# Attention and routed experts on one core: routed tiles sorted by batch, final norms of seven batches placed among the tiles

## The edit

The routing gives every tile after the first eight a rank by the batch in which its first row lies (route_order, route_table), and the tile list is written in that order. Batch b is then complete once 4b + 11 tiles have been scattered (DONE). For batches 0 to 6, a group of four tiles carries one batch's final norm: SP loads x2 and acc_d of the batch into two buffers, VectorE makes the statistics in the second tile of the group, ScalarE applies the norm in the third, VectorE adds the residual in the fourth, and SP stores the batch. Batch 7 alone is treated after the last tile, in two halves. The loops over tiles have bodies of four tiles where they had two. GpSimd issues the gather of tile i+3 ahead of the scatter of tile i where it came behind it, and the y_out of ScalarE waits for the scatter's own semaphore. The lists ORDER, LAST_ORDER and TAIL are in a new order; END is gone. The diff, cut to its core:

```diff
+ORDER = [("ln1_stats",), ("G", 0), ("ctx",), ("G", 1), ("G", 2), ("H", 0), ("ctx_out",), ("channel_stats",), ("H", 1), ("group_mean",),
...
-TAIL = [("G", 0), ("route_top1", 1), ("route_top2", 1), ("H", 0), ("route_slots",), ("H", 1), ("route_positions",), ("G", 1), ("H", 2),
-         ("D", 0), ("G", 2), ("G", 3), ("one_hots", 0), ("G", 4), ("H", 3), ("H", 4), ("invert", 0), ("G", 5), ("D", 1), ("H", 5),
...
+LAST_ORDER = [("H", 0), ("G", 0), ("route_probs", 0), ("G", 1), ("ctx",), ("H", 1), ("ctx_out",), ("G", 2), ("channel_stats",), ("G", 3),
...
+TAIL = [("G", 0), ("route_top1", 1), ("G", 1), ("route_top2", 1), ("H", 0), ("H", 1), ("route_slots",), ("H", 2), ("G", 2), ("D", 0),
+         ("route_order",), ("G", 3), ("route_positions",), ("route_table",), ("one_hots", 0), ("G", 4), ("D", 1), ("H", 3), ("G", 5),
+         ("invert", 0), ("one_hots", 1), ("H", 4), ("D", 2), ("invert", 1), ("one_hots", 2), ("invert", 2), ("D", 3), ("H", 5),
...
+GROUP = 4
+DONE = [min(GROUP * b + 11, NTILE) for b in range(B)]
...
             sp.wait_ge(prep_lo, NSLOT * NG)
-            for n in range(B):
-                if n == NEAR:
-                    sp.wait_ge(gu_done, FC * (2 * B + NTILE))
-                sp.dma_start(x2_rows[n], batch_rows(x2_d, n)).then_inc(x2_loaded[n], 16)
-            sp.wait_ge(dn_done, FC * (2 * B + NTILE + 1))
-            sp.wait_ge(scattered, 16 * TT * NTILE)
-            for n in range(B):
-                sp.dma_start(y_rows[:, n], batch_rows(acc_d, n)).then_inc(acc_loaded[n], 16)
-            for n in range(B):
-                sp.wait_ge(out_made[n], 1)
-                sp.dma_start(batch_rows(of, n), x2_rows[n]).then_inc(out_stored, 16)
-            sp.wait_ge(out_stored, 16 * B)
+            sp.dma_start(x2_end, batch_rows(x2_d, B - 1)).then_inc(x2_end_loaded, 16)
+            for b in range(B - 1):
+                if b > 0:
+                    sp.wait_ge(out_stored, 16 * b)
+                sp.dma_start(x2_mid, batch_rows(x2_d, b)).then_inc(x2_loaded, 16)
+                sp.wait_ge(scattered, 16 * TT * DONE[b])
+                sp.dma_start(y_mid, batch_rows(acc_d, b)).then_inc(acc_loaded, 16)
+                if b == B - 2:
+                    sp.wait_ge(scattered, 16 * TT * NTILE)
+                    sp.dma_start(y_end, batch_rows(acc_d, B - 1)).then_inc(acc_end_loaded, 16)
+                sp.wait_ge(out_made, b + 1)
+                sp.dma_start(batch_rows(of, b), x2_mid).then_inc(out_stored, 16)
+            for h in range(2):
+                sp.wait_ge(end_made, h + 1)
+                sp.dma_start(batch_rows(of, B - 1)[:, 2 * h:2 * h + 2], x2_end[:, 2 * h:2 * h + 2]).then_inc(out_stored, 16)
+            sp.wait_ge(out_stored, 16 * (B + 1))
...
 
-            def scatter(i, r, ahead=True):
-
+            def scatter(i):
 
                 pool.wait_ge(y_made, (2 * B + i + 3) * TT)
+                wait(pool, scattered, 16 * TT * i)
                 g.tensor_copy(idxc[:, 4:6], idx_s[:, bass.ds(i * TT, TT)]).then_inc(idxs_made, 1)
                 pool.wait_ge(idxs_made, i + 1)
                 passed(pool)
                 for t in range(TT):
                     g.indirect_dma_start(acc_d, bass.IndirectOffsetOnAxis(ap=idxc[:, 4 + t:5 + t], axis=0), ysb[:, t * D:(t + 1) * D], None,
                                          compute_op=ALU.add).then_inc(scattered, 16)
-                if ahead:
-                    gather_x(i + 3, r, False)
-                pool.wait_ge(scattered, 16 * TT * (i + 1))
-                passed(pool)
-                pool.sem_inc(y_added, 1)
+
+            def mid_root(b):
+                pool.wait_ge(cmb_ve, b + 1)
+                g.tensor_tensor(rstd[0][:, :], ve[0][:, :], mhalf[:, :], ALU.pow).then_inc(cmb_rstd, 1)
 
...
             gather_x(2, 0, False)
-            with pool.Fori(0, (NTILE - 3) // 2) as pair:
-                scatter(2 * pair, 1)
-                scatter(2 * pair + 1, 0)
+            for i in range(E + GROUP):
+                gather_x(i + 3, (i + 1) % 2, False)
+                scatter(i)
+            with pool.Fori(0, B - 2) as b:
+                for j in range(GROUP):
+                    i = GROUP * b + E + GROUP + j
+                    gather_x(i + 3, (j + 1) % 2, False)
+                    scatter(i)
+                    if j == 0:
+                        mid_root(b)
             for i in range(NTILE - 3, NTILE):
-                scatter(i, 0, False)
-
-
-            for step in END:
-                kind, n = step
...
-                    if n >= 4:
-                        pool.wait_ge(cmb_norm, n - 3)
-                    g.tensor_tensor(rstd[n % 4][:, :], ve[n % 4][:, :], mhalf[:, :], ALU.pow).then_inc(cmb_rstd, 1)
+                scatter(i)
+                if i == NTILE - 3:
+                    mid_root(B - 2)
+            for h in range(2):
+                pool.wait_ge(cmb_ve, B + h)
+                g.tensor_tensor(rstd[1 + h][:, 0:2], ve[1 + h][:, 0:2], mhalf[:, 0:2], ALU.pow).then_inc(cmb_rstd, 1)
...
                 else:
-                    act.wait_ge(y_added, routed + 1)
+                    wait(act, scattered, 16 * TT * routed)
                     act.wait_ge(yw_made, routed + 1)
...
+            def mid(b, n, c):
+                if b is not None and n == 2 and c >= 2:
+                    if c == 2:
+                        act.wait_ge(cmb_nmr, b + 1)
+                        passed(act)
+                    row = y_mid[:, c - 2, :]
+                    ins = a.activation(row, row, ACT.Identity, bias=cmb_shift[0][:, c - 2:c - 1], scale=rstd[0][:, c - 2:c - 1])
+                    if c == FC - 1:
+                        ins.then_inc(cmb_norm, 1)
+
+            def routed(i, r, slot, before, turn=True, b=None, n=0):
...
+                for c in range(1, FC):
+                    gate_up(t, c, slot)
+                    hidden_hi(t, c - 1)
+                    lay_out(i, c)
+                    mid(b, n, c)
+                    if c == 3:
+                        if before is not None:
+                            if isinstance(i, int) and i == 1:
+                                act.wait_ge(y_stored, 16 * (2 * B + 1))
+                            y_out(t - 1, 1 - r, before, i - 1)
+                        if turn:
+                            turned_x(i + 1, 1 - r)
+
...
+                if kind == "route_order":
+                    pe.wait_ge(order_made, 1)
+                    te.matmul(att_ps[2][:, 0:NCOL], ones[:, :], picked, start=True, stop=True).then_inc(order_spread, 1)
...
-                    rl(v.tensor_tensor_scan(ends, one8, tiles, 0.0, ALU.mult, ALU.add))
-                    rl(v.tensor_tensor(base_, ends, tiles, ALU.subtract))
-                    v.scalar_tensor_tensor(out=extra, in0=ends, scalar=-1.0, in1=rev[:, :], op0=ALU.add, op1=ALU.add)
+                    c3 = r_s.rearrange("p (b t e) -> p b t e", b=B, t=NT)[:, :, NT - 1, :]
+                    rl(v.tensor_scalar(seg_i.rearrange("p (b e) -> p b e", e=E), c3, float(TW - 1), float(TW), ALU.add, ALU.max))
+                    rl(v.tensor_scalar(seg_i, seg_i, 8, None, ALU.logical_shift_right))
+                    rl(v.tensor_copy(seg_n, seg_i))
+                    rl(v.tensor_tensor_scan(ends, one8, seg_n[:, 56:64], 0.0, ALU.mult, ALU.add))
+                    rl(v.tensor_tensor(base_, ends, seg_n[:, 56:64], ALU.subtract))
                     rl(v.tensor_scalar(start, base_, float(TW), None, ALU.mult))
                     rl(v.tensor_tensor(te8(r_x), te8(r_x), start.rearrange("p (o e) -> p o e", o=1).to_broadcast([P, NTB, E]), ALU.add))
+                if kind == "route_order":
+
+                    b8 = base_.rearrange("p (o e) -> p o e", o=1).to_broadcast([P, B, E])
+                    v.tensor_scalar(seg_l[:, 0:E], seg_n[:, 0:E], -1.0, None, ALU.add)
+                    v.tensor_copy(seg_ve[:, 64:128].rearrange("p (b e) -> p b e", e=E), rev[:, :].rearrange("p (o e) -> p o e", o=1).to_broadcast([P, B, E]))
+                    rl(v.tensor_tensor(seg_l[:, E:64], seg_n[:, E:64], seg_n[:, 0:56], ALU.subtract))
+                    rl(v.tensor_tensor_scan(seg_z, ones[:, 0:64], seg_l, 0.0, ALU.mult, ALU.add))
+                    v.tensor_scalar(order[:, 0:1], row_i[:, 0:1], -float(E), None, ALU.add)
+                    rl(v.scalar_tensor_tensor(out=seg_v, in0=seg_n, scalar=-float(E), in1=seg_z, op0=ALU.add, op1=ALU.subtract))
+                    rl(v.tensor_tensor(te8(seg_v), te8(seg_v), b8, ALU.add))
+                    rl(v.tensor_scalar(seg_oh, seg_z, order[:, 0:1], None, ALU.is_le))
+                    rl(v.tensor_reduce(order[:, 1:2], seg_oh, AX.X, ALU.add))
+                    rl(v.tensor_scalar(seg_oh, iota16[:, 0:64], order[:, 1:2], None, ALU.is_equal))
+                    s2 = seg_ve.rearrange("p (a n) -> p a n", a=2)
+                    rl(v.tensor_tensor(s2, s2, seg_oh.rearrange("p (o n) -> p o n", o=1).to_broadcast([P, 2, 64]), ALU.mult))
```

(283 more changed lines are left out.)

35 lines of the change are left out of this document (removed), and 19 rows, old and new, of tables (LAST_ORDER, ORDER, TAIL).

## What the kernel has to compute

```python
x = x + layernorm(attention(layernorm(x)))          # (8, 512, 256)
xf = layernorm(x).reshape(4096, 256)
def ffn(v, gw, uw, dw):
    return silu(v @ gw.T) * (v @ uw.T) @ dw.T
probs = softmax(xf @ gate_w.T)                       # 8 experts
topw, topi = top_k(probs, 2); topw = topw / topw.sum(-1)
y = ffn(xf, shared) + sum(topw_e * ffn(xf, expert_e) over the two chosen e)
out = x + layernorm(y)
```

## Where the time went without the edit

| | before |
|---|---|
| median of 3 runs | 951.48 us (940.33 to 953.48) |
| the profiled execution | 946.63 us |
| span of its trace | 944.9 us |
| busy: PE, DVE, ACT, POOL | 86%, 69%, 50%, 31% of the span |
| HBM traffic | 49.09 MB read, 27.39 MB written |

### Profiler output for the unedited kernel

The page is one execution under the profiler, slowest core; times in us unless marked ns, Lnnn a source line. Parts: engine busy times, 40 slices in busy tenths (PEclk is TensorE's granted clock), DMA queues, the critical chain, the costliest instruction groups (busy, mean ns, idle before and its releaser), DMA issues.

```text
span 944.9 us, 21457 instructions
## 1 busy us (share of the span) xinstructions
PE 814.7 (86%) x6598; PEld 673.5 (71%) x6599; DVE 651.7 (69%) x1692; ACT 476.2 (50%) x1055; POOL 288.4 (31%) x310
## 2 busy tenths in 40 slices
PE   4679999999999998676899999999999999999900
PEld 1457777777767677464788888888888888888800
DVE  4599998989998978894776455555555555545437
ACT  2044645464645456232656555555555555555525
POOL 1001000000010100062245444444444545554333
PEclk9799998999998999797999999999999999999965
DMA  4113333232415041301125233222222222333264
GB/s 189 45 67 119 96 112 127 81 131 76 161 70 184 24 159 61 111 13 46 24 46 168 51 48 51 46 45 45 45 45 45 45 45 45 47 49 45 50 224 178
DMA packets 47048, 76.96 MB, mean 81 GB/s; under 512 B 8256, under 2 KB 38720, under 8 KB 45824
## 3 DMA queue, kind: packets, MB, share of 16 engines
q1 hardware_dynamic: 32016, 55.46, 16.5%
q0 software_dynamic: 14976, 20.78, 13.8%
HBM read 49.09 MB, written 27.39 MB: 81 GB/s over the span
## 4 chain that ended last, share of the span: by engine, by line
PE 46%; DVE 26%; issue 10%; DMA 9%; ACT 4%; POOL 4%; POOLq 1%; ACTq 0%; DVEq 0%; SPq 0%
PE ps L802 27%; PE ps L817 11%; DMA attw<-xn_d,idxc 4%; DVE hf L1079 3%; DVE mx L1108 2%; DVE hT L1089 2%; DMA x_d<-att 2%; POOL acc_d L565 2%; DVE st L1059 2%; PE ps L949 2%; PE ps L884 2%; DVE att L1068 2%; DMA acc_d<-ysb,idxc 2%; ACT att L695 2%; DVE wgu L1139 1%
## 5 line engine op out<-in xcount | busy, mean ns | idle before, releaser
L802 PE MATMUL ps<-xhl,wgu 128*128 128x256 f16 x3630 | 457.1, 277 | 9.4 <-DVE hf L1079 7.7
L802 PEld LDWEIGHTS ps<-xhl,wgu 128*128 (+1 forms) x3630 | 359.5, 100 | 65.3 <-DVE hf L1079 9.0
L1079 DVE SCALAR_TENSOR_TENSOR hf<-ps,sc,silu 128x256 f32<-128x256 f32 x330 | 159.6, 484 | 176.9 <-ACT silu L615 136.4
L817 PE MATMUL ps<-wdn,hT 128*128 (+1 forms) x1870 | 255.8, 273 | 12.6 <-DVE hT L1089 12.4
L615 ACT ACTIVATE silu<-ps,sc 128x256 f32<-128x256 f32 x275 | 130.1, 473 | 238.4 <-PE ps L802 231.9
L817 PEld LDWEIGHTS ps<-wdn,hT 128*128 128x128 f16 x1870 | 181.5, 98 | 40.8 <-DVE hT L1089 11.1
L565 POOL DMA_INDIRECT acc_d<-ysb,idxc x78 | 125.6, 1610 | 44.7 <-POOL idxc L561 31.1
L506 POOL TENSOR_TENSOR rstd<-ve,mhalf 128x4 f32<-128x4 f32 (+1 forms) x32 | 29.8, 930 | 337.6 <-DVE ve L1064 281.2
L629 ACT CAST hT<-hf 128x256 f16<-128x256 f32 x275 | 109.3, 397 | 22.4 <-DVE hf L1079 12.1
L1089 DVE TENSOR_TENSOR hT<-hf,hT 128x256 f16<-128x256 f32 x275 | 115.6, 420 | 1.7
L554 POOL DMA_INDIRECT attw<-xn_d,idxc x78 | 85.6, 1097 | 44.9 <-POOL idxc L550 32.5
(11 more groups left out here) (194 smaller groups left out, 812.5 us busy)
## 6 DMA issues: line engine op xcount, KB each, us to landing
wgu<-in_gu SPq DMA_DIRECT2D x8, 1408.0 KB, 6.2
att<-in_x SPq DMA_DIRECT2D x16, 512.0 KB, 4.1
wdn<-in_dn SPq DMA_DIRECT2D x8, 768.0 KB, 8.3
x_d<-att SPq DMA_DIRECT2D x8, 512.0 KB, 2.9
xn_d<-att SPq DMA_DIRECT2D x8, 512.0 KB, 3.0
acc_d<-ysb SPq DMA_DIRECT2D x16, 256.0 KB, 2.2
wdn<-acc_d SPq DMA_DIRECT2D x8, 512.0 KB, 6.6
att<-x_d SPq DMA_DIRECT2D x5, 512.0 KB, 4.4
```

Of the source, the lines that this page charges most:

```text
L802: ins = te.matmul(o, slot_gu(slot, hw, k, j), x(hx, k), start=(n == 0), stop=(n == len(TERMS) - 1))
L817: ins = te.matmul(y_bank(u, tt), h(hh), slot_dn(slot, c, hw), start=(c == 0 and n == 0 and tt == 0), stop=(c == FC - 1 and n == 1 and tt = ...
L1079: v.scalar_tensor_tensor(out=hf[lo:P, c % 2 * TW:(c % 2 + 1) * TW], in0=up, scalar=scale_of(slot, 1, lo, P), in1=silu[lo:P, c % 2 * TW:(c ...
```

## Timing with the edit

The changed kernel takes 912.26 us (median of 4 runs, 904.66 to 913.65) against 949.84 us for the kernel before (4 runs, one more than were known ahead of the prediction, 940.33 to 953.48).

A forecast was written before the change was run, and what follows sets the result against it. The prediction took GpSimd's root and engines alternating with it to pace the end, PE the tiles, DVE the routing. 951.5 - 23 - 2.5 + 4 gave 930, set to 927 us as the profiled run lay under the median; range 914 to 940 us.

The forecast's parts named there:

- The end: Serial stretch after the last scatter, 36 us for eight batches: one batch of about 13 us stays, 23 us go.
- the path of one batch: After the last scatter: load 3.6 us, statistics 2, root 1 to 2, norm 1.5, half addition 0.6, store 3; about 13.
- The earlier gather: At the first tiles, PE busy 17.3 of 20 us: removes part of the idle time, 2 to 3 us gained.
- The norms among the tiles: Seven norms in the tiles, each adding about 4 us of DVE and 2.4 of ACT to four tiles: 2 us cost.
- The fear that DVE would stand in each group for a transfer: In tile groups: DVE waits for batch loads, 2 us a group; with lists and routing costing 10 us, about 952 us.
- The routing: Routing stretch bound by DVE (54.2 of 60 us): gains some fifteen short DVE operations, loses a shorter chain; 2 us cost.
- the lists: New orders of steps (ORDER, LAST_ORDER, TAIL): taken as zero, give or take 6 us.
- The 3 us taken off: On the whole time: 930 us lowered to 927 us because the profiled run lay 5 us under the median.

## Looking back

### Why the time fell below the forecast

The forecast was 927 us, with 914 to 940 as its range; measured were 912.26 us, against 949.84 us before. The main cause of the gain is the end: from the landing of the last scatter to the end of the span it took 36.1 us when eight batches were normalised there, and takes 12.4 us with one, 23.7 us less. The second cause is the earlier gather: put alone into the old kernel it brought the time from 948.13 to 937.60 us, and with it put back behind the scatter the new kernel took 923.41 us.

1. **The end, forecast at 23 us less: right, with errors that cancelled in part.** It was 23.7 us. For the path of one batch 13 us were forecast and 12.4 measured. But the load took 4.6 us where 3.6 were taken, and GpSimd's root, taken at 1 to 2 us, cost nothing: the batch is treated in two halves, and the root of the first ran beside the statistics of the second. So the total was closer than its pieces, which is in part luck.

2. **The earlier gather, forecast at 2 to 3 us: the term that was mis-sized.** A gather is the indirect load of a tile's rows, and a tile's turn is the first thing that PE does with them. The prediction saw a gain in the first tiles alone, from one 20 us stretch (17.33 busy), and took 88.5 busy of 90 us elsewhere for a full engine. From first to last turn the tiles took 11.4 us less: 3.5 us in the first six intervals, near the forecast, and 8.0 us in the other 32, which it had at nothing. With the gather alone put into the old kernel it was 8.6 us, 2.9 in the first six and 5.6 in the other 32.

   In the old trace PE was busy 433.05 of these 445.80 us. Of the 12.75 us without work, 7.1 lie in the first six intervals, and 4.7 of them are still there after the change; 5.6 lie in small pieces in the other 32, and none of them is left. So 8.0 us of time without work went, 2.4 in the first six intervals and 5.6 in the others. The remaining 3.4 of the 11.4 us are a shorter busy time for the same matmuls; what shortened it is not known.

   What made the small pieces was not read either. A gather was issued only after the scatter that waits for y_out, ScalarE's writing of the tile's result. That was 4.5 to 5.5 us ahead of its turn in nearly every tile from the fourth on, while the data mostly needed 3 to 4 us from the second issue and a GpSimd issue itself took 1 to 1.6 us. From y_out to the turn this chain took 11.7 us in a late tile of the kernel with the gather put back, where PE has 11.35 us of work for a tile. In the old kernel from 500 to 880 us PE waited for a gather eight times, 6.5 us in all, seven times at the end of one of the eight late intervals above 11.5 us. There the chain through GpSimd's queue set the pace, not PE. With the gather nearly one tile earlier the distance is 14.7 us, and PE waits for none from the seventh tile on.

   GpSimd's own row hides this: there a gather takes 1.0 us, and the engine is only half busy (47.9 of 100 us from 600 to 700 us in the old kernel). The Trainium skill's page "Perfetto Trace Analysis", section "Per-instruction lifecycle", says that the profiler closes such a row when the descriptors have been generated, not when the data has moved. The trace agrees: in the kernel with the gather put back, the row of one late gather ran from 875.16 to 876.15 us, and the turn that needed its data could begin only at 879.07 us.

3. **The norms among the tiles, forecast to cost 2 us: no cost is seen.** All intervals from the seventh tile on are 11.35 or 11.36 us, in tiles that carry a piece of a norm and in those that don't. The pieces fell into time in which DVE and ACT waited anyway. The groups of DVE in the tiles of the changed kernel show them (line, operation, shapes, count, busy us, mean ns, idle before):

```profile
L1468 DVE BATCH_NORM_STATS2 st<-att 128x6 f32<-128x256 f32 x28 | 10.4, 415 | 0.0
L1506 DVE TENSOR_TENSOR att<-att 128x512 f32<-128x512 f32 x12 | 8.2, 684 | 0.0
L1473 DVE BATCH_NORM_AGGREGATE mv<-st 128x2 f32<-128x6 f32 x28 | 2.6, 155 | 0.0
L1477 DVE TENSOR_SCALAR ve<-mv 128x4 f32<-128x4 f32 x7 | 1.2, 178 | 1.1 <-DVE mv L1473 0.3
L1480 DVE SCALAR_TENSOR_TENSOR small<-mv,rstd 128x4 f32<-128x4 f32 x7 | 1.1, 156 | 0.0
```

   No group waited for a load of a batch or for GpSimd's root. The fear that DVE would stand in each group for a transfer did not come true. They may not be free without the earlier gather: with it put back, the kernel with norms among its tiles took 3.7 us longer from first to last turn than the old kernel. The norms are not the only difference between these two, so the cause stays open.

4. **The routing, forecast to cost 2 us, and the lists, taken as zero: not told apart.** The first tile was turned at 434.8 us before and 435.0 us after, so together they cost nothing that shows; DVE was busy 1.6 us longer up to there (373.2 against 371.6 us). But two executions with the same code up to there differed by 5.5 us (429.5 and 435.0 us), which PE's busy time for the same matmuls matches (5.6 us, at a mean granted clock of 0.94 and 0.93), and with the two old lists of the batch stage put back the kernel took 907.63 us, a ratio whose interval overlaps that of the full change. A cost of 2 us, and a gain that hides it, remain possible.

5. **The sum.** On the spans, 23.7 + 11.4 + 0.8 - 0.2 = 35.7 us. The forecast had 23 + 2.5 - 4 = 21.5 us, and took off 3 us more as the profiled run had lain under the median. Of the 14.2 us between the two sums 8.9 us are the tiles (11.4 where 2.5 stood), 2 us the norms, 1.8 us the routing and the lists, and 1.5 us the end and the last tile. The 3 us taken off rest on no piece of the kernel; without them the forecast would have been 930 us and further off.

### What to carry to other kernels

Take an engine's idle time from the whole stage, not from one stretch of it, and look at the interval from one tile to the next: an engine that is 98% busy (88.5 of 90 us here) can still be paced by another one's chain. For each prefetch, read the distance from its issue to its use and compare it with the time until its data lands; where it stands behind a store in the same queue, its distance is set by that store's own wait. The norms moved into the tiles were free here beside gathers issued 14.7 us ahead; that they would not be with late ones is suggested and not shown, so give the prefetches room first.

### What was not expected of the hardware

GpSimd's root over 128x4 elements took 1.01 us on average in the batch stage and 1.63 us among the tiles, as the groups of the changed kernel show.

```profile
L519 POOL TENSOR_TENSOR rstd<-ve,mhalf 128x4 f32<-128x4 f32 x24 | 24.2, 1009 | 280.0 <-DVE ve L1080 280.0
```

```profile
L583 POOL TENSOR_TENSOR rstd<-ve,mhalf 128x4 f32<-128x4 f32 x7 | 11.4, 1634 | 0.0
```

Among the tiles most of the difference lies in how the rows overlap: each of the seven begins about 0.5 us before the row of the scatter ahead of it ends, and only about 1.1 us of it lies behind that.

```profile
601.30 1.58 POOL L578 DMA_INDIRECT acc_d<-ysb,idxc  x1 [0.30 <-issue]
602.33 1.64 POOL L583 TENSOR_TENSOR rstd<-ve,mhalf 128x4 f32<-128x4 f32 x1
```

The end of the old kernel shows another difference. Three roots during which DVE ran only statistics and small operations took 1.01 to 1.04 us; five that began within 0.2 us after DVE had started an addition of 128x1024 elements took 1.92 to 2.03 us. That the addition held GpSimd back fits all eight, and no run tested it.

```profile
918.50 1.01 POOL L592 TENSOR_TENSOR rstd<-ve,mhalf 128x4 f32<-128x4 f32 x1 [0.99 <-DVE ve L1495]
...
920.33 1.23 DVE L1505 TENSOR_TENSOR att<-att,wdn 128x1024 f32<-128x1024 f32 x1
...
920.50 1.92 POOL L592 TENSOR_TENSOR rstd<-ve,mhalf 128x4 f32<-128x4 f32 x1 [1.00 <-DVE ve L1495]
```

The last scatter of 128 KB landed 3.7 us after its issue began. By the fit in the Trainium skill's page "DMA: Bandwidth & Descriptors", section "Anatomy of one DMA — SWDGE (gpsimd) path", an estimate is 2.3 us (2.0 us and 131,072 bytes at 436 GB/s). The measurement decides: in the five traces the last scatter took 3.5 to 3.8 us, and the one ahead of it up to 5.6 us.
